# The first attention of a two-layer model on eight cores: from one turn per pair of heads to one pipeline of 48 steps over all pairs

## What was changed

The tiles of a pair become six steps, (0, 3), (1, 2), 4, 5, 6 and 7, and the steps of all pairs are one sequence of 48. In turn n TensorE transposes step n-1, computes the scores of step n+1, does one sixth of the next pair's projections and the values of step n-1. Queries, keys, values and projection weights have two buffers, in space that other stages use. Transposes and projections take three PSUM banks in rotation. The sums' reciprocals are spread by a copy on GpSimd and one transpose a tile, copied out with the probabilities. Pair 0 takes its queries and keys from the penalty stage. Ties are dropped tile by tile, in the order 3, 1, 2, 4, 5, 6, 7, the first three ahead of the first shift.

```diff
--- before.py
+++ after.py
                 for half in range(2):
                     dve.wait_ge(qk_done, half + 1)
-                    nc.vector.tensor_scalar(m.qT[0:HD0, half * HALF:(half + 1) * HALF], m.ps[0:HD0, half, :],
-                                            m.qkvb[0:HD0, 0:1], -1.0 / 8, ALU.add, ALU.mult).then_inc(qk_ready, 1)
+                    nc.vector.tensor_scalar(m.qT[:, half * HALF:(half + 1) * HALF], m.ps[:, half, :],
+                                            m.qkvb[:, 0:1], -1.0 / 8, ALU.add, ALU.mult).then_inc(qk_ready, 1)
 ...
 class Dropping:
 
+    ORDER = [3, 1, 2, 4, 5, 6, 7]
+    PLACE = {t: p for p, t in enumerate(ORDER)}
 ...
+STEPS = [(0, 3), (1, 2), (4,), (5,), (6,), (7,)]
+NS = len(STEPS)
+PROJECTED = [(0, 0), (1, 0), (2, 0), (2, 1), (0, 1), (1, 1)]
 ...
+        for half in range(2):
+            self.project_at[0, 2, half] = self.add("act")
+        for n in range(self.n + 1):
+            if n:
+                self.first[n - 1] = len(self.groups)
+                for k in range(len(self.pieces(n - 1))):
+                    self.add("act" if k % 2 == 0 else "dve")
+                self.last[n - 1] = len(self.groups) - 1
+            if self.project(n):
+                self.project_at[self.project(n)] = self.add("dve" if self.project(n)[1] == 0 else "act")
 ...
+    def tiles(self, n):
+        return STEPS[n % NS]
+
+    def project(self, n):
+        if n >= (PAIRS - 1) * NS:
+            return None
+        return (n // NS + 1, *PROJECTED[n % NS])
+
+    def at(self, i, n):
+        return HALF if len(self.tiles(n)) == 2 and i == 0 else 0
+
+    def blocks(self, n):
+        return [(i, h, k) for i, t in enumerate(self.tiles(n)) for h in range(2) for k in range(t + 1)]
+
+    def slot(self, n, i, h, k):
+        return self.blocks(n).index((i, h, k))
+
+    def pieces(self, n):
+        seq = self.blocks(n) + [(i, None, None) for i in range(len(self.tiles(n)))]
+        count = -(-len(seq) // 4)
+        cuts = [len(seq) * c // count for c in range(count + 1)]
+        return [(a, seq[a:b]) for a, b in zip(cuts, cuts[1:])]
+
 ...
+        SB, TB, YB = [0, 2], [4, 5, 6], 7
 ...
-        SB, GB = [0, 2], [4, 5]
-        AHEAD = 5
-        YB = [6, 7]
 ...
+                def spread(pool, n):
+                    c = len(tn.tiles(n))
+                    pool.wait_ge(rsum_ready, n + 1)
+                    nc.gpsimd.tensor_copy(m.spread[:, n % 2, 0:c * P].rearrange("p (n d) -> p n d", d=HD0),
+                                          bcast(m.rsum[:, n % 2 * 4:n % 2 * 4 + 2 * c].unsqueeze(2), P, 2 * c, HD0)
+                                          ).then_inc(spread_ready, 1)
+
+                dropping.pool_same(pool, dropping.ORDER[0])
+                for p, t in enumerate(dropping.ORDER):
+                    if p + 1 < NSEL:
+                        dropping.pool_same(pool, dropping.ORDER[p + 1])
                     dropping.pool_drop(pool, t)
+                    if p >= 3:
+                        spread(pool, p - 3)
+                for n in range(NSEL - 3, N):
+                    spread(pool, n)
 ...
+                def bank(g):
+                    copied(pe, g - 3)
+                    return TB[g % 3]
+
+                def project(pair, j, half):
 ...
+                def scores(n):
+                    it = n // NS
+                    if n:
+                        pe.wait_ge(shifted, tn.unit0[n])
+                    if it:
+                        for j in range(2):
+                            if n % NS == 0:
+                                copied(pe, tn.project_at[it, j, 0])
+                            elif n % NS == 2:
+                                copied(pe, tn.project_at[it, j, 1])
+                    for i, t in enumerate(tn.tiles(n)):
 ...
+                def turn(n):
+                    seen = 0
+                    for p, (s0, piece) in enumerate(tn.pieces(n)):
+                        b = bank(tn.first[n] + p)
+                        for s, (i, h, k) in enumerate(piece):
+                            o = m.ps[:, b, s * P:(s + 1) * P]
+                            if h is None:
+                                if seen >= 0:
+                                    pe.wait_ge(spread_ready, n + 1)
+                                    seen = -1
+                                src = m.spread[:, n % 2, i * P:(i + 1) * P]
+                            else:
+                                if k == 0:
+                                    seen += 1
+                                    pe.wait_ge(probs_ready, tn.unit0[n] + seen)
+                                at = tn.at(i, n) + k * P
+                                src = m.prob[:, n % 2 * 2 + h, at:at + P]
+                            ins = nc.tensor.transpose(o, src, m.ident[:])
+                        ins.then_inc(filled, 1)
+
+                def values(n):
+                    it = n // NS
+                    all_copied(pe, n)
+                    if n % NS == 0:
+                        for half in range(2):
+                            copied(pe, tn.project_at[it, 2, half])
+                    if n:
+                        pe.wait_ge(y_ready, n)
+                    else:
 ...
-                        pe.wait_ge(rsum_ready, it * NT + t + 1)
-                        for h in range(2):
-                            ins = nc.tensor.matmul(m.ps[h * HD0:(h + 1) * HD0, bank, P:2 * P],
-                                                   bcast(m.rsum[:, t % 2, h:h + 1], P, HD0), m.ident[:], start=True, stop=True)
-                        ins.then_inc(values_done, 1)
 ...
+                for n in range(N + 1):
+                    if n:
+                        turn(n - 1)
+                    if n + 1 < N:
+                        scores(n + 1)
+                    if tn.project(n):
+                        project(*tn.project(n))
+                    if n:
+                        values(n - 1)
 ...
+                for p in range(3):
+                    dropping.dve_drop(dve, dropping.ORDER[p])
+                shift(0)
+                for n in range(N + 1):
+                    if n:
+                        evac(n - 1)
+                    if n + 2 < NS:
+                        dropping.dve_drop(dve, dropping.ORDER[3 + n])
+                    if n + 1 < N:
+                        shift(n + 1)
+                    if tn.project(n) and tn.project(n)[1] == 0:
+                        queries(tn.project(n)[0], tn.project(n)[2])
+                    if n < N:
+                        sums(n)
+                    if n:
+                        finish(n - 1)
 ...
+                def exp(n):
+                    for i, t in enumerate(tn.tiles(n)):
+                        w, at = P * (t + 1), tn.at(i, n)
+                        for h in range(2):
+                            q, u = heads(n, i).start + h, tn.unit0[n] + 2 * i + h
+                            act.wait_ge(shifted, u + 1)
+                            x = m.prob[:, n % 2 * 2 + h, at:at + w]
+                            nc.scalar.activation(x, x, ACT.Exp, bias=m.nmax[:, q:q + 1], scale=-1.0,
+                                                 accum_out=m.esum[:, q:q + 1]).then_inc(probs_ready, 1)
 ...
+                exp(0)
+                for n in range(N + 1):
+                    if n:
+                        evac(n - 1)
+                    if n + 1 < N:
+                        exp(n + 1)
+                    if tn.project(n) and tn.project(n)[1]:
+                        pair, j, half = tn.project(n)
+                        (keys if j == 1 else values_out)(pair, half)
 ...
+    m.qTs = [m.qT[:], flat["pack"]]
+    m.kTs = [m.kT[:], m.wk[:, 1:1 + T]]
+    m.vs2 = [m.v[:], m.xv[:, 3:3 + T].rearrange("p (t c) -> p t c", t=NT)]
+    m.wsts = [m.wst[:], m.wqkv[:, 0:3 * P]]
+    m.spread = m.w1[:, 0:4 * P].rearrange("p (k c) -> p k c", k=2)
```

More of the change, by code:

```diff
@@ L407, in dve_drop @@
+    def dve_drop(self, dve, t):
+        nc, m, p = self.nc, self.m, self.PLACE[t]
         i, w, pen, thr, same, drop = self.buffers(t)
         need, signs = m.need[:, i:i + 1], m.count[:, i:i + 1]
[L409 to L427, removed]
@@ new lines, in dve_drop @@
+        ch = Chain(dve, self.step, 5 * p)
+        if p >= 2:
+            dve.wait_ge(self.dropped, p - 1)
+        dve.wait_ge(self.same_ready, p + 1)
+        ch.link(nc.vector.tensor_tensor_scan(drop, bcast(m.ones[:, 0:1], P, w), same, 0.0, ALU.mult, ALU.add))
+        dve.wait_ge(self.signs_ready, p + 1)
+        ch.link(nc.vector.tensor_tensor(need, signs, drop[:, w - 1:w], ALU.subtract))
+        ch.link(nc.vector.tensor_scalar(need, need, -0.5, m.want[:, 2, i:i + 1], ALU.mult, ALU.add))
@@ new lines, with __init__, add, done_by @@
+STEPS = [(0, 3), (1, 2), (4,), (5,), (6,), (7,)]
+NS = len(STEPS)
+PROJECTED = [(0, 0), (1, 0), (2, 0), (2, 1), (0, 1), (1, 1)]
+class Turns:
+    def __init__(self):
+        self.n = PAIRS * NS
+        self.groups = []
```

(165 more changed lines are left out.)

226 lines of the change are left out of this document (43 added, 183 removed).

## The program it belongs to

```python
# x: (2, 1024, 128); first attention: 16 heads of 64
xn = layernorm(x)
q, k, v = split(xn @ W_attn.T + b_attn)
att = q @ k.T / 8, causal
S = relu(att of head 0), without column 0 and the diagonal
FF = cumsum of S over the rows above
att = att - FF                       # for every head
keep = the min(203, i + 1) columns with the smallest FF in row i (stable), and the diagonal
y = softmax(where(keep, att, -inf)) @ v
x = x + y @ W_proj.T + b_proj + experts(xn)
x = x + delta_attention(layernorm(x)) + two layers of (window attention, mlp)
```

## The kernel as it stood

| | us |
|---|---|
| median of 3 runs (894.42 to 902.39) | 897.78 |
| span of the profiled execution, core 1 | 898.8 |
| spans of the 8 cores in it | 880.6 to 898.8 |
| PE busy | 682.0 (76%) |
| DVE busy | 505.2 (56%) |
| ACT busy | 425.5 (47%) |
| POOL busy | 90.9 (10%) |
| L843 ACT exponentials | 98.8 |
| L755 DVE shift and row minimum | 92.0 |
| L660 PE scores | 86.0 |
| L679 PE transposes | 85.9 |
| L696 PE values | 81.6 |

### One profiled run, no edit

How to read it: one execution, slowest core, us unless ns; L and a number is a source line. 1 busy time by engine, 2 the same in 40 slices (tenths; PEclk the granted TensorE clock), 3 DMA queues, 4 the chain that set the end, 5 groups by cost and what they waited for, 6 DMA issues and landing times. The chain is left out here.

```text
span 898.8 us, 17574 instructions; the slowest of 8 cores (880.6 to 898.8 us)
## 1 busy us (share of the span) xinstructions
PE 682.0 (76%) x6572; PEld 437.9 (49%) x6572; DVE 505.2 (56%) x1718; ACT 425.5 (47%) x1006; POOL 90.9 (10%) x82
## 2 busy tenths in 40 slices
PE   4967888756598898898988987667545578866894
PEld 2432222233365655665655655256544337743783
DVE  4548999988855454645544462358431345524552
ACT  1059999972246455645555462132110145424452
POOL 1300000035410000000000000001000042204220
PEclk9977677666699999999999999759655568866886
DMA  3100000000000000000000000020000010020000
GB/s 89 38 24 12 24 25 18 5 3 7 0 1 10 9 1 10 1 10 2 10 1 10 1 1 1 0 77 2 4 4 4 3 28 1 1 76 29 0 1 6
DMA packets 11635, 12.47 MB, mean 14 GB/s; under 512 B 4248, under 2 KB 8992, under 8 KB 11552
## 3 DMA queue, kind: packets, MB, share of 16 engines
q1 hardware_dynamic: 11552, 11.36, 4.4%
HBM read 11.22 MB, written 0.13 MB: 13 GB/s over the span
## 5 line engine op out<-in xcount | busy, mean ns | idle before, releaser
L843 ACT ACTIVATE prob<-prob,nmax 128x256 f32<-128x256 f32 (+7 forms) x128 | 98.8, 772 | 112.4 <-DVE nmax L755 112.4
L755 DVE CUSTOM_DVE_ANT_0 prob<-ps,pen 128x256 f32<-128x256 f32 (+7 forms) x128 | 92.0, 756 | 61.8 <-PE ps L660 61.0
L284 ACT ACTIVATE yT<-pen,cand 128x1024 bf16<-128x1024 f32 (+1 forms) x124 | 114.1, 923 | 0.8
L679 PE MATMUL ps<-ident,prob 128*128 128x128 f32 x576 | 85.9, 287 | 31.6 <-ACT pT L855 31.6
L660 PE MATMUL ps<-kT,qT 64*128 64x512 f32 (+3 forms) x384 | 86.0, 555 | 24.1 <-DVE nmax L755 23.5
L679 PEld LDWEIGHTS ps<-ident,prob 128*128 128x128 f32 x576 | 63.0, 144 | 51.7 <-ACT prob L843 36.5
L696 PEld LDWEIGHTS ps<-pT,v 128*64 128x64 f32 x1152 | 65.4, 143 | 40.8 <-issue 29.9
L696 PE MATMUL ps<-pT,v 128*64 128x128 f32 x1152 | 81.6, 289 | 1.8 <-DVE pT L767 1.8
L767 DVE COPY pT<-ps 128x128 f32<-128x128 f32 (+3 forms) x96 | 46.9, 489 | 53.0 <-PE ps L679 52.5
L310 DVE TENSOR_SCALAR_CACHE_REDUCE yT<-pen,cand 128x640 bf16<-128x640 f32 (+2 forms) x93 | 62.5, 698 | 0.4
L660 PEld LDWEIGHTS ps<-kT,qT 64*128 64x128 f32 x384 | 33.5, 196 | 53.0 <-DVE nmax L755 32.0
(11 more groups left out here) (350 smaller groups left out, 1284.4 us busy)
## 6 DMA issues: line engine op xcount, KB each, us to landing
pack<-in_packs SPq DMA_DIRECT2D x9, 256.0 KB, 2.6
wst<-in_qkv_packs SPq DMA_DIRECT2D x8, 192.0 KB, 2.3
wqkv<-in_wqkv SPq DMA_DIRECT2D x2, 768.0 KB, 6.0
srelu<-in_rope SPq DMA_DIRECT2D x2, 512.0 KB, 4.5
w<-in_w SPq DMA_DIRECT2D x2, 341.0 KB, 3.1
xp<-in_x SPq DMA_DIRECT2D x1, 512.0 KB, 3.9
wprojT<-in_wprojT SPq DMA_DIRECT2D x1, 512.0 KB
wo<-in_wo SPq DMA_DIRECT2D x2, 256.0 KB, 6.9
```

The source lines that it names most:

```text
L284: nc.scalar.activation(m.junk[:, joff(t):joff(t) + P * (t + 1)], m.pen[:, t, 0:P * (t + 1)], ACT.Sign, bias=m.candf[:, i:i + 1], scale=-1. ...
L679: ins = nc.tensor.transpose(m.ps[:, GB[g % 2], (k - k0) * P:(k - k0 + 1) * P], m.prob[:, u % 4, k * P:(k + 1) * P], m.ident[:])
L755: nc.vector.tensor_tensor_reduce(m.prob[:, u % 4, 0:w], m.psf[:, SB[h] * HALF:SB[h] * HALF + w], m.pen[:, t, 0:w], 1.0, 3.0e38, ALU.add, A ...
L843: nc.scalar.activation(m.prob[:, u % 4, 0:w], m.prob[:, u % 4, 0:w], ACT.Exp, bias=m.nmax[:, u % 4:u % 4 + 1], scale=-1.0, accum_out=m.esu ...
```

## On the chip

Run time went down by 4.2%.

The changed kernel takes 858.24 us (median of 5 runs, 857.72 to 864.02), the kernel before 897.44 us beside it: a ratio of 0.958 (95% interval 0.9546 to 0.9614; the two medians alone give 0.956), so 4.2% less time. Some executions show a slower state, with the cores of one die at a lower clock, and every time given here is a median without them. The profiled execution spans 862.3 us on its slowest core, core 5; the other seven span 845.8 to 853.3 us. Core 5 came 6 to 9 us later into the attention than the others, so lengths of stretches are compared here, and not times of day.

What follows compares the result with a forecast made beforehand. The prediction took TensorE to bound the settled pairs and VectorE pair 0. Savings of 20 us over six pairs, 3 in the last and 13 in pair 0 sum to 36 us off 897.8: 862 us, range 848 to 880.

Steps and rivals of the forecast that it cites:

- the settled pairs: In the attention's settled stretch: 35.4 us of TensorE work plus 2 us of waits, 37.4 us a pair, 20 us saved over six.
- the first pair: Pair 0, bounded by VectorE: sheds its query and key projection and waits on TensorE; about 58 us for 70, estimated 13 saved.
- the last: The last pair of the attention: 3 us saved.
- The first reason for the shorter wait: In settled pairs: a whole step of scores comes between an exponential and its transposes; no size of its own.
- The projections in the gaps: In settled pairs: the change puts the projections into TensorE's gaps; no size of its own.
- The way to slower: In settled pairs: shared banks and late ScalarE copies stall TensorE over 1 us more each step; about 907 us, slower chance 0.02.

## Looking back

### Why the prediction was right, and where its reasons were not

The forecast was 862 us in 848 to 880, faster; measured were 858.24 us. The direction, the place and the bottleneck held: TensorE bounds the settled pairs, VectorE bounds the first one, and what changed is the attention (40.7 us less there, 39.2 us less in the whole kernel). But the parts were off by more than the sum: on the core that was split, the settled pairs gave 28.7 us where 20 were forecast, the first pair 10.7 for 13 and the last 3.2 for 3. The closeness of 862 to 858.24 is in part luck.

**The main cause** is that TensorE waits less in each settled pair of heads, one of those between the first and the last: 36.04 us a pair instead of 40.63, in which it stands idle 1.30 us instead of some 5. The largest part of that comes from a third PSUM bank under the transposes, taken from the two of the values. Built up from kernels that were run, by the length of a pair:

| kernel | settled pair, us | step |
|---|---|---|
| before | 40.63 | |
| the same with a third bank for the transposes | 38.63 | -2.00 |
| with one sequence, second buffers, projections between the steps, still one tile a step and sums by matmul | 38.36 | -0.27 |
| with tiles 0 and 3, and 1 and 2, in one step | 36.99 | -1.37 |
| with the sums spread by GpSimd and a transpose: the changed kernel | 36.04 | -0.95 |

So the third PSUM bank is the largest part, the pairing of small tiles the second, the way of the sums the third, in this order of building up. The parts lean on each other. With the bank taken out of the changed kernel a pair is 39.65 us, a loss of 3.6. With single tiles in it 38.26, a loss of 2.2. And GpSimd's copy is worth 0.1 us with single tiles (38.36 to 38.26), where the transposes wait 0.7 us for it, but 0.95 us with paired ones.

**The settled pairs were mis-sized.** The prediction put 37.4 us a pair, 35.4 of work and 2 of waits, and so 20 us for six pairs; they gave 28.7. The waits came to 1.30 us. The work came to 34.76 us, and it is no fixed quantity: the same 298 matmuls show 34.76 us busy in the changed kernel, 36.02 with single tiles and 36.16 with two banks, while the weight loads show 23.34, 23.35 and 23.22. So the busy time of the matmuls grew where the engine was fed worse, with its work unchanged. The Trainium skill, "Perfetto Trace Analysis", section "Identifying the Most-Contended Engine", calls matmul busy time a poor measure of headroom for its pipelining and points to the weight loads' busy share; the trace agrees in so far as the weight loads' busy time stayed where it was while that of the matmuls rose with the length of the pair. Taking the busy time of before as a floor, less the matmuls that go, hid a part of the gain.

**The first reason for the shorter wait was wrong.** The prediction held that the change puts a whole step of scores between an exponential and its transposes. The old code already ran scores of s + 1, values of s - 1, transposes of s, and the new sequence has the same cyclic order. What let the transposes go on was the third bank, which the prediction named beside it without a size: with it alone the old kernel took 885.21 us against 902.52, and the transposes waited 1.4 to 1.7 us a pair instead of 3.3. The projections in the gaps, also named, came in the runs only together with the one sequence and the second buffers. These three gave 0.27 us a pair in sum: the scores' waits on VectorE at the small tiles (1.3 us a pair) went, and the matmuls' busy time rose by 0.9. The pairing of small tiles, 1.37 us a pair, wasn't named. It shows as 0.51 us less idle and 0.86 us less busy time of TensorE (38.36 to 36.99 us a pair), and no single wait that would explain it.

**The first pair came out nearly as said, with errors against each other.** The estimate was 13 us saved, where its own lengths, 58 us for 70, make 12; measured were 10.7. That the pair sheds waits on TensorE held: VectorE's waits for TensorE's scores and transposes and for ScalarE's copy of the sums fell from 14.4 to 6.0 us. It missed that VectorE's two small operations on the bias now stand ahead of the drops of ties and wait 7.9 us for TensorE; put behind the first three drops they give back 5.4 us of the attention, and that kernel took 849.33 us (ratio to before 0.9423; part of this is the slowest core's, not the edit's). Against it worked something that no sum had: the operations of the drops on VectorE took 34.0 us together instead of 36.6 (last section); that this passed into the time is argued from the sums and wasn't tested.

**The way to slower did not happen.** It held that a strict rotation of banks and ScalarE's copies behind the exponentials would stall TensorE over 1 us more in each of six steps. With three banks TensorE waits 1.0 us a pair for ScalarE's copies of the values' projections and 0.3 for those of the transposes, and that is all. With two banks in the same rotation a pair was 3.6 us longer, and 2.4 of its 3.3 us of waits were for copies of projections. So the sharing of the rotation is a real cost there. What the place of ScalarE's copies adds was not tested.

### What to carry to other kernels

Where a TensorE stage waits for the engine that empties its PSUM banks, look for a bank that can be freed before the order of the work is changed: here one bank taken from a double-buffered output gave 2.00 of the 4.59 us a pair, and without it all the rest of the change together gave 1.0. Putting small tiles together in one step gave another 1.37. Judge such a change by the length of a stretch and not by TensorE's busy time, which moved by up to 1.4 us a pair with the same matmuls. And when a step is moved to a stage's start, look at which engine bounds that start: two operations of 0.16 us ahead of the queue cost 5.4 us.

### What the runs showed of the hardware that was not expected

One VectorE operation on a single column took between 0.16 and 1.84 us. It computes how many ties to keep, and stands behind the prefix scan of the drops. Timeline of the kernel before, core 1: VectorE's scan and that operation (L418), with GpSimd's addition (L402).

```profile
217.05 1.75 DVE L415 TENSOR_TENSOR_SCAN srelu<-ones,silu 128x768 f32<-128x768 f32 x1
217.22 2.91 POOL L402 TENSOR_TENSOR pen<-pen,srelu 128x640 f32<-128x640 f32 x1 [2.96 <-DVE srelu L427]
218.84 1.30 DVE L418 TENSOR_TENSOR need<-count,srelu 128x1 f32<-128x1 f32 x1
```

The small operation ends at 220.14 us and GpSimd's at 220.13. After the change the same addition on 640 columns meets the shifts, which read PSUM, in place of the scan:

```profile
226.99 0.42 DVE L815 CUSTOM_DVE_ANT_0 prob<-ps,pen 128x256 f32<-128x256 f32 x1
227.16 1.54 POOL L405 TENSOR_TENSOR pen<-pen,srelu 128x640 f32<-128x640 f32 x1 [3.27 <-DVE srelu L429]
```

It takes 1.54 us instead of 2.91. The seven small operations took 6.7 us together before and take 2.9 us after. Where scans and GpSimd still meet after the change, they can get longer too: GpSimd's comparison (L398) on 896 columns took 4.06 us beside a scan, and 2.52 in the kernel before, beside shifts; the scan on 896 columns took 2.81 us beside a comparison, and 2.02 in the kernel before, beside an addition. The seven scans took 11.4 us together instead of 10.4, so the drops as a whole took 2.6 us less on the engine that bounds the first pair.

By the Trainium skill, "SBUF — State Buffer", section "SBUF: two separate sides", VectorE with two SBUF inputs and GpSimd reading SBUF take turns on one pair of ports, each holding it for a whole operation. For GpSimd's addition the trace agrees, with the ends at 220.14 and 220.13 us; each of the seven times in both traces that the small operation took 0.5 us or more beside an addition, the two ended within 0.03 us of each other. For GpSimd's comparison the measurement differs. After the change:

```profile
237.93 2.86 POOL L398 TENSOR_SCALAR past<-pen,cand 128x1024 f32<-128x1024 f32 x1
238.12 2.81 DVE L420 TENSOR_TENSOR_SCAN srelu<-ones,silu 128x896 f32<-128x896 f32 x1
```

The two run side by side for 2.67 us, and beside the comparison of 4.06 us the small operation ended at 232.44 us, 1.52 us before it. No run here took one of the two engines' operations away, so the cause is read from the times and was not tested by itself.
